# Perceiver layer pair on eight cores: the last batches of the first cross-attention and the sums and quantising of the block weights in another order

### Which function is being tuned?

```python
x = x + L0_xattn(layernorm(x), ctx)          # 16 heads, softmax over 257 keys; ends in @ Wo
x = x + L0_attn(layernorm(x))                # causal, qkv = x @ w_qkv.T, rotary
x = x + L0_ffn(layernorm(x))                 # 32 experts, 4 of them weighted
x = x + L1_xattn(layernorm(x), ctx)          # q, k with rmsnorm
x = x + L1_attn(layernorm(x))                # block attention and gated FFN on ternary weights
x = x + L1_ffn(layernorm(x))                 # weights looked up: w = lut[idx], lut of 16

def _weight_quant(w):                        # L1_attn: qkv_w, o_w, ffn_down_w
    scale = 1.0 / jnp.maximum(jnp.mean(jnp.abs(w)), 1e-05)
    return jnp.clip(jnp.round(w * scale), -1, 1) / scale
```

### Which lines change?

First cross-attention (`masked`): the addition of a projected part to `x` goes behind the division of the next batch (`inverse`); in the last two batches ScalarE takes both halves of the turned probabilities together and ahead of the work for other stages; the last chunk of the look-up has all eight pairs on ScalarE (three were on GpSimd); what is left of the look-up is done before the stage's last addition, no longer at the opening of the self-attention; GpSimd's fifth piece of the split weights goes behind the split context. Second cross-attention: the weights' sums go from heads 8, 9 and 10 of the queries to heads 1, 2 and 4, the means from head 13 to head 7, and nine of now twelve quantising steps (qkv in two halves) go to heads 7 to 15; the three for `o` stay in the batches. The sums wait for three loads, not four.

```diff
     def choose(self, eng, c, k):
...
+        all_scalar = c == self.CHUNKS - 1
+        by_scalar = [v for v in (to, other) if all_scalar or v < self.SCALAR_PAIRS]
+        by_gpsimd = [v for v in (to, other) if not all_scalar and v >= self.SCALAR_PAIRS]
...
@@ xattn_batches, vector
-            if b in PART_AT:
+            if b in PART_AT and not masked:
                 add(0, b - PART_AT[0])
             if meanwhile:
                 meanwhile.vector(eng, b, 1)
             if b + 1 < B:
                 inverse(b + 1)
+            if b in PART_AT and masked:
+                add(0, b - PART_AT[0])
             if meanwhile:
                 meanwhile.vector(eng, b, 2)
         if tail:
             tail().vector_ahead(eng)
+        if masked:
+            for step in meanwhile.steps_left():
+                step(eng)
         add(1, len(PART_AT))
@@ xattn_batches, scalar
         for b in range(B):
+
+            at_once = masked and b >= B - 2
             if b + 1 < B:
                 exps(b + 1)
-            elif b > 0:
+            elif not masked:
                 take_pT(b - 1, 1)
-            if meanwhile:
+            if meanwhile and not at_once:
                 meanwhile.scalar(eng, b, 0)
             if b > 0:
                 take_output(b - 1)
             take_pT(b, 0)
+            if at_once:
+                take_pT(b, 1)
+                meanwhile.scalar(eng, b, 0)
             if meanwhile:
                 meanwhile.scalar(eng, b, 1)
             if closing and b == B - 2:
                 closing().scalar_heads(eng)
-        take_pT(B - 1, 1)
+        if not masked:
+            take_pT(B - 1, 1)
         take_output(B - 1)
+        if masked:
+            for c, v in meanwhile.pairs_left():
+                meanwhile.look_up.scalar_pair(eng, c, v)
@@ Meanwhile
-    PAIRS_BY = (2, 4, 5, 5, 6, 7, 8, 9, 10, 10, 12, 14, 15)
+    PAIRS_BY = (2, 4, 5, 5, 6, 7, 8, 9, 10, 10, 12, 14, 15, 15, 16, 17)
...
+        last = self.look_up.CHUNKS - 1
+        self.pairs = [(c, v) for c in range(self.look_up.EARLY, last) for v in range(self.look_up.SCALAR_PAIRS)]
+        self.pairs += [(last, v) for v in range(self.look_up.PAIRS)]
...
+    def pairs_left(self):
+        return self.pairs[self.PAIRS_BY[-1]:]
+
+    def weight_rest(self, eng, n):
+        eng.wait_ge(self.heads, n + 1)
+        head, rest, raw = self.piece(n)
+        in_pieces(rest_of, eng, 128, raw, head, rest).then_inc(self.rests, 1)
@@ self_attention, gpsimd
         norms.gpsimd_rests(eng)
+        weights.weight_rest(eng, NW - 1)
         tile_root(pl, eng, 1, 1)
-        weights.look_up.gpsimd_pairs(eng, LookUp.CHUNKS - 1)
@@ self_attention, vector
             norm(0)
-            for n, step in enumerate(weights.steps_left()):
-                sums_upto(min(n, 8))
-                step(eng)
             sums_upto(8)
@@ self_attention, scalar
-            for n, (c, v) in enumerate(weights.scalar_pairs_left()):
-                squares_upto(n + 1)
-                weights.look_up.scalar_pair(eng, c, v)
             squares_upto(12)
@@ l1x_queries, vector
-                if h in (8, 9, 10):
-                    ahead().sums(eng, h - 8)
-                if h == 13:
+                if h in (1, 2, 4):
+                    ahead().sums(eng, (1, 2, 4).index(h))
+                if h == 7:
                     ahead().vector_means(eng, ps[:, 5, 0:3])
+                if h >= NH - BlockWeights.WITH_QUERIES:
+                    ahead().quantise_step(eng, h - NH + BlockWeights.WITH_QUERIES)
@@ l1x_queries, tensor
-                if h == 12:
+                if h == 6:
                     ahead().tensor(eng, ps[:, 5, 0:3])
@@ BlockWeights
+    ORDER, WITH_QUERIES = (("qkv", 0, 2), ("qkv", 1, 2), ("down", 0, 1), ("o", 0, 1)), 9
...
-        n = 2 * b + spot // 2
-        if spot == 1 or n >= 3 * len(self.sizes):
-            return
+        n = self.WITH_QUERIES + 2 * b + spot // 2
+        if spot != 1 and n < 3 * len(self.ORDER):
+            self.quantise_step(eng, n)
+
+    def quantise_step(self, eng, n):
...
+        (k, part, parts), step = self.ORDER[n // 3], n % 3
+        j = list(self.sizes).index(k)
+        d = {"qkv": pl.wqkv, "o": pl.wo, "down": pl.wd}[k]
+        c = slice(part * self.sizes[k] // parts, (part + 1) * self.sizes[k] // parts)
+        w = self.loaded[k][:, c]
...
     def sums(self, eng, j):
         if j == 0:
-            eng.wait_ge(self.s["w_in"], 64)
+            eng.wait_ge(self.s["w_in"], 48)
```

More of the change, by code:

```diff
@@ L340, in gpsimd_pairs @@
     def gpsimd_pairs(self, eng, c):
+        assert c < self.CHUNKS - 1
         for v in range(self.SCALAR_PAIRS, self.PAIRS):
@@ L348, in choose @@
         to, other, bit = self.TREE[k]
-        by_scalar = [v for v in (to, other) if v < self.SCALAR_PAIRS]
-        by_gpsimd = [v for v in (to, other) if v >= self.SCALAR_PAIRS]
+        all_scalar = c == self.CHUNKS - 1
+        by_scalar = [v for v in (to, other) if all_scalar or v < self.SCALAR_PAIRS]
+        by_gpsimd = [v for v in (to, other) if not all_scalar and v >= self.SCALAR_PAIRS]
         if by_scalar:
@@ L863, in scalar @@
         now = 2 * b + half
[L864 to L867, removed]
+        for n in range(self.PAIRS_BY[now - 1] if now else 0, self.PAIRS_BY[now]):
+            self.look_up.scalar_pair(eng, *self.pairs[n])
         n = b - (B - self.NW)
@@ L882, in steps_left @@
         return self.steps[self.STEPS_BY[-1]:]
-    def scalar_pairs_left(self):
-        first = self.look_up.EARLY * self.look_up.SCALAR_PAIRS + self.PAIRS_BY[-1]
-        return [divmod(n, self.look_up.SCALAR_PAIRS) for n in range(first, self.look_up.CHUNKS * self.look_up.SCALAR_PAIRS)]
+    def pairs_left(self):
[4 more added lines that the diff above has]
+        in_pieces(rest_of, eng, 128, raw, head, rest).then_inc(self.rests, 1)
     def gpsimd(self, eng):
-        for n in range(self.NW):
+        for n in range(self.NW - 1):
             if n == self.GPSIMD_PAIRS_BEFORE:
                 self.look_up.gpsimd_pairs(eng, self.look_up.WHOLE)
-            eng.wait_ge(self.heads, n + 1)
-            head, rest, raw = self.piece(n)
-            in_pieces(rest_of, eng, 128, raw, head, rest).then_inc(self.rests, 1)
+            self.weight_rest(eng, n)
 class KeyNorms:
@@ L2032, in __init__ @@
         self.queries_made = pl.queries_made
-        self.s = {k: pl.sem(f"bl_{k}") for k in ("w_in", "ahead_in", "split", "wq", "wsummed", "quantised")}
+        self.s = {k: pl.sem(f"bl_{k}") for k in ("w_in", "up_in", "ahead_in", "split", "wq", "wsummed", "quantised")}
     def sync(self, eng):
@@ L2040, in sync @@
             eng.dma_start(self.loaded[k][:, :], ap[f"L1_{k}T"]).then_inc(self.s["w_in"], 16)
-        eng.dma_start(self.up_loaded[:, :, :], ap["L1_upT"]).then_inc(self.s["w_in"], 16)
+        eng.dma_start(self.up_loaded[:, :, :], ap["L1_upT"]).then_inc(self.s["up_in"], 16)
         eng.wait_ge(pl.rows_stored, 16 * GQ)
@@ L2056, in split_up @@
         eng.memset(self.ones[:, :], 1.0).then_inc(s["split"], 1)
-        eng.wait_ge(s["w_in"], 64)
+        eng.wait_ge(s["up_in"], 16)
         in_pieces(leading_bits, eng, 256, self.up_loaded[:, :, :], pl.up[0][:, :, :]).then_inc(s["split"], 1)
@@ L2074, in vector @@
     def vector(self, eng, b, spot):
-        n = 2 * b + spot // 2
-        if spot == 1 or n >= 3 * len(self.sizes):
-            return
+        n = self.WITH_QUERIES + 2 * b + spot // 2
+        if spot != 1 and n < 3 * len(self.ORDER):
+            self.quantise_step(eng, n)
+    def quantise_step(self, eng, n):
         pl, done = self.pl, self.s["quantised"]
-        j, step = divmod(n, 3)
-        k, d = list(zip(self.sizes, (pl.wqkv, pl.wo, pl.wd)))[j]
-        w = self.loaded[k][:, :]
+        (k, part, parts), step = self.ORDER[n // 3], n % 3
[3 more added lines that the diff above has]
+        w = self.loaded[k][:, c]
         if n == 0:
@@ L2092, in vector @@
         else:
-            eng.tensor_scalar(d[:, :, :].rearrange("p a b -> p (a b)"), w, 1.0, None, ALU.min).then_inc(done, 1)
+            eng.tensor_scalar(d[:, :, :].rearrange("p a b -> p (a b)")[:, c], w, 1.0, None, ALU.min).then_inc(done, 1)
     def scalar(self, eng, b, half):
```

### What does the profiler show before the change?

One profiled execution on the slowest core, in us unless ns is written; L12 is line 12 of the kernel. 1 busy time (PEld: TensorE's weight loads), 2 busy tenths in 40 slices (PEclk: granted clock), 3 DMA queues, 4 the chain that ended last, 5 costly groups with the idle time before them and its releaser, 6 DMA issues.

```text
span 495.8 us, 6948 instructions; the slowest of 8 cores (485.7 to 495.8 us)
## 1 busy us (share of the span) xinstructions
PE 404.1 (82%) x2425; PEld 302.3 (61%) x2425; DVE 325.1 (66%) x743; ACT 240.0 (48%) x486; POOL 162.4 (33%) x222
## 2 busy tenths in 40 slices
PE   0799887896979989979887998998977898765686
PEld 0698443473647666666566888987644565533475
DVE  1799899777295868859716666444669953567432
ACT  1678575576366627624525554444356763122120
POOL 1354619457425047920000322117233432110000
PEclk9999897796999989989797999999998999958786
DMA  7993320000013005020019352459113300000000
GB/s 225 315 336 138 127 87 0 1 1 1 0 21 149 2 3 191 1 90 0 1 39 399 115 189 99 170 163 278 24 42 86 87 0 1 0 1 0 1 0 21
DMA packets 8642, 42.20 MB, mean 85 GB/s; under 512 B 2592, under 2 KB 3360, under 8 KB 5664
## 3 DMA queue, kind: packets, MB, share of 16 engines
q1 hardware_dynamic: 8176, 41.37, 24.9%
q10 hardware_dynamic: 432, 0.40, 0.3%
HBM read 40.32 MB, written 1.44 MB: 84 GB/s over the span
## 4 chain that ended last, share of the span: by engine, by line
PE 45%; DVE 31%; ACT 9%; issue 7%; DMA 4%; ACTq 1%; SPq 1%; POOL 1%; DVEq 0%
PE ps L196 8%; PE ps L198 7%; PE ps L197 7%; PE ps L793 5%; DVE lu_pair L359 4%; DVE lut_weights L359 3%; DMA lu_index<-L_idx 3%; PE ps L1933 3%; DVE kn_sums L1000 2%; PE ps L1332 2%; PE ps L782 2%; PE ps L780 2%; DVE l0x_mx L643 1%; DVE l1x_prob L652 1%; PE ps L1649 1%
## 5 line engine op out<-in xcount | busy, mean ns | idle before, releaser
L992 ACT ACTIVATE kn_squares<-ps 128x512 f32<-128x512 f32 (+1 forms) x68 | 40.4, 597 | 24.3 <-PE ps L198 19.8
L1000 DVE TENSOR_REDUCE kn_sums<-kn_squares 128x4 f32<-128x512 f32 (+1 forms) x68 | 42.5, 674 | 8.7 <-ACT kn_squares L992 8.6
L172 POOL TENSOR_TENSOR ex_rest<-ex_loaded,ex_head 128x256 fp32r<-128x256 f32 x36 | 27.8, 798 | 47.3 <-ACT ex_head L1494 46.8
L773 PE MATMUL ps<-ctxT,QO 128*128 128x257 f32 x128 | 37.2, 425 | 1.7 <-DVE l1x_mx L632 1.1
L214 POOL TENSOR_TENSOR rstd_all<-veps_all,minus_half 128x1 f32<-128x1 f32 x12 | 6.8, 570 | 90.7 <-DVE veps_all L208 90.6
L196 PE MATMUL ps<-kn_wk_head,kn_ctx_head 128*128 128x512 f32 (+1 forms) x68 | 30.2, 444 | 3.2 <-ACT kn_squares L992 2.2
L343 POOL TENSOR_SCALAR lu_pair<-lu_low_bit,lu_difference,lu_table 128x536 f32<-128x536 int32 x18 | 21.1, 1177 | 31.8 <-DVE lu_pair L359 31.8
L773 PEld LDWEIGHTS ps<-ctxT,QO 128*128 128x128 f32 x128 | 23.8, 203 | 8.9 <-issue 3.5
L198 PE MATMUL ps<-kn_wk_head,kn_ctx_rest 128*128 128x512 f32 (+1 forms) x68 | 26.9, 395 | 0.0
L197 PE MATMUL ps<-kn_wk_rest,kn_ctx_head 128*128 128x512 f32 (+1 forms) x68 | 26.8, 394 | 0.0
L721 ACT ACTIVATE l0x_prob<-ps,l0x_nb 128x257 f32<-128x257 f32 x32 | 14.9, 472 | 23.5 <-DVE l0x_nb L645 23.3
(11 more groups left out here) (333 smaller groups left out, 1135.9 us busy)
## 6 DMA issues: line engine op xcount, KB each, us to landing
ex_loaded<-L_experts SPq DMA_DIRECT2D x8, 1152.0 KB, 7.1
l1x_rkr<-key_norm_scratch SPq DMA_DIRECT2D x32, 128.5 KB, 2.8
sa_wqkv_loaded<-L_wqkvT SPq DMA_DIRECT2D x1, 2560.0 KB, 30.6
s_wo<-L_Wo SPq DMA_DIRECT2D x1, 2048.0 KB, 20.0
sa_wo<-L_woT SPq DMA_DIRECT2D x1, 2048.0 KB, 7.5
lw_wo<-L_Wo SPq DMA_DIRECT2D x1, 2048.0 KB, 17.6
l1q_wq<-L_WqT SPq DMA_DIRECT2D x1, 2048.0 KB, 7.5
s_wqT<-L_WqT SPq DMA_DIRECT2D x1, 1536.0 KB, 13.4
```

Source lines behind the costliest of these rows:

```text
L172: return eng.tensor_tensor(rest.bitcast(F32R), src, head, ALU.subtract)
L773: eng.matmul(ps[:, g, 0:CS], q, ctxT, start=not masked, stop=True).then_inc(sm["scored"], 1)
L992: eng.activation(self.squares[n % self.RING][0:m, :], self.pl.ps[0:m, self.BANKS[n % 2], :], ACT.Square).then_inc(s["squared"], 1)
L1000: eng.tensor_reduce(self.sums[0:m, c, a * GQ:(a + 1) * GQ], self.squares[n % self.RING][0:m, :].rearrange("p (h d) -> p h d", h=GQ), AX.X, ...
```

### How fast was the old version?

| what | us |
|---|---|
| median of the runs | 501.3 |
| the profiled execution's own time | 497.57 |
| its span on the slowest core | 495.8 |
| TensorE matmul busy | 404.1 (82%) |
| VectorE busy | 325.1 (66%) |
| ScalarE busy | 240.0 (48%) |
| GpSimd busy | 162.4 (33%) |
| chain that ended last | TensorE 45%, VectorE 31%, ScalarE 9%, issue 7%, DMA 4% |

### Did it help?

Change in run time: -2.5%.

The changed kernel takes 489.6 us against 501.25 us beside it, each the median of six executions: about 12 us faster, where 7 us were forecast and 491.3 us was the low end of the range. Without the executions in which both cores of a pair, or a whole die, ran at a markedly lower clock, whose times are left out from here on, the medians are 489.1 and 501.2 us and the ratio is 0.975 (95% interval 0.971 to 0.979).

What follows compares the result with a forecast made beforehand. The prediction took hand-overs, not an engine, to bound the end of the first cross-attention. Terms of 2.5 and 2.9 us (5.4 us) plus net 1.8 us gave 7.2 us, 494.3 us; it predicted 494.5 us, range 491.3 to 498.5.

Steps and rivals of the forecast that it cites:

- Step 1: End of first cross-attention: ScalarE taking both halves at once brings the last products some 3 us earlier, counted as 2.5 us.
- Step 2: Opening of self-attention: without look-up pairs between, key norms take 9.9 not 11.9 us, VectorE's 0.9 us delay goes: 2.9 us.
- left-over steps: End of first cross-attention: the ten look-up steps left fit into the 11.71 us VectorE idles for the last projection.
- Step 3: Second cross-attention: five sixths of the quantising steps leave, 2.5 us back, less 0.7 us lost in the queries: net 1.8 us.
- about 5 us: Second cross-attention: time per batch at which ScalarE and TensorE hold it once VectorE's steps have left.
- the sum of 7.2 us: Whole kernel: 5.4 us from first cross-attention and self-attention opening plus net 1.8 us from second cross-attention and queries, giving 494.3 us.

### Why was the prediction wrong?

The direction was right, the size was not: 7 us were forecast for a change that measured 12 us, and the likeliest time of 494.5 us lay above all six executions of the changed kernel that are compared here (488.2 to 490.5 us). Of the 12 us, 8.5 us are left when all such executions of both kernels are pooled (497.6 and 489.1 us in the middle).

**The main cause of the gain is twofold.** First, every core does less in series. The second cross-attention falls from 64.3 to 60.5 us and its queries from 28.3 to 28.0 us on the median core; with only the sums and quantising steps moved the kernel took 489.2, 497.0 and 497.2 us, with a median core 2.4 to 4.3 us below the 489.4 us of the kernel before. Behind the first cross-attention's last projection the look-up no longer stands between the key norms: 13.5 us to the self-attention's first VectorE operation became 10.6 us on a core at the full clock. Over all executions with a record of the cores the median core went from 489.4 to 483.9 us, 5.5 us: the larger part of the gain.

Second, the time is that of the slowest of eight cores, and that core came nearer to the others. In thirteen executions of the kernel before it lay 1.8 to 9.9 us above the median core, 5.6 us in the middle one; in six of the changed kernel 2.6 to 3.6 us. Part of that arises at the end of the first cross-attention. In three traces with that stage as before, 5 of 22 cores (a pair at 0.81 is not counted) were granted 0.79 to 0.84 of TensorE's clock from 100 to 133 us and began the self-attention's pieces at 149.0 to 151.6 us, against medians of 144.5 to 145.3 us. In six traces of five kernels that changed this stage, 48 cores, the lowest was 0.89 and the latest start 145.9 us. Not all of the excess comes from there. The five late cores ended between 0.1 us below and 10.1 us above the median of their trace, and with matmuls put into TensorE's gaps of the kernel before, where all eight cores were granted 1.00 here and the spread of their time from the last maxima to the first piece fell from 2.8 to 0.8 us, the slowest core still ended 3.6 and 5.3 us above the median. The Trainium skill, "TensorE: Matmul & The Clock Gate" (Part 1, What's actually happening), says that the array's clock is set by how busy TensorE has been; by that filling run, with 33.0 us busy in 33 and a clock of 1.00, the trace agrees.

**Step 1, the last products and the last projection 2.5 us earlier because ScalarE takes both halves at once: wrong, it gained nothing.** The wait of 1.20 us for the second half did go away. But ScalarE's context heads, 2.00 us, which had stood between the halves, now stand ahead of the last batch: TensorE waits 2.29 us and not 0.78 us for that batch's first half, and 1.50 us and not 0.87 us for the output ahead of the projection, as other work of ScalarE stands there too. On cores at the full level the projection starts no earlier (120.3 to 121.9 us on six cores before, 121.6 to 123.2 us on four after), and with the order of the halves put back in the changed kernel the first of these waits is 0.82 us and the kernel took 487.7 us. The step was also priced on the profile's slowest core, at the lower level there: its two matmuls of 512 columns took 2.08 us where a core at the full level needed 1.13 us, and VectorE idled 11.71 us for the projection where such a core shows 7.88 us.

**Step 2, 2.9 us from the look-up leaving the self-attention: right**, 13.5 to 10.6 us on every core. The left-over steps did not quite fit into VectorE's wait; the addition behind them starts about 1.2 us after the projection's end (131.50 us against 130.33 us), and the 10.6 us contain this.

**Step 3, 2.5 us from the second cross-attention less 0.7 us in the queries: mis-sized.** It was 3.8 us and a gain of 0.2 us (28.26 to 28.03 us on the median core), 4.0 us and not 1.8 us. The batches that lost their steps go from 28.6 us for five to 24.8 us. Five batches at the "about 5 us" that the forecast itself gave would have been 3.6 us off and not 2.5 us. And the sums cost the heads nothing in the end, as VectorE waited for TensorE's products between the heads: for the copies of the queries 7.9 us in all before and still 5.0 us after.

**What was left out: the slowest core.** The sum was made for one core and put the spread of the cores at nothing. A time that is a maximum over eight cores also moves with their spread: its excess over the median core went from 5.6 us to about 3.2 us between the middle executions, some 2.4 of the pooled 8.5 us. How the rest of the first comparison's 12 us divides is not known, as the cores of the kernel before were not recorded there.

That the sum of 7.2 us lies near the 5.5 us of the median core is partly luck: step 1 was too high by its 2.5 us, step 3 too low by 2.2 us. (And 501.3 us less 7.2 us is 494.1 us, not 494.3 us.)

**What stays open.** Why some cores fall to the lower level for long ahead of the last projection, and which part of the change prevents it, is not settled. The five late cores have two things in common that none of the other 17 has. They had been at the lower level shortly before, and TensorE then stood idle for 2.03 to 2.72 us, and not 0.78 us, for ScalarE's half ahead of the last but one batch's products. Core 5 and core 2 of the kernel before, windows view:

```profile
95.00:100.00 5.00, 4.20 (x9) 2.31 (x10) 4.89 (x11) 1.72 (x6) 2.54 (x4) 0.66 0.00 0
...
95.00:100.00 5.00, 4.44 (x17) 3.21 (x18) 4.89 (x11) 1.71 (x5) 2.29 (x4) 1.00 0.01 3
```

and timeline, core 5 first:

```profile
114.82 1.10 PE L780 MATMUL ps<-l0x_pT,l0x_ctx 128*128 128x512 f32 x2 [2.03 <-ACT l0x_pT L709]
...
113.34 1.10 PE L780 MATMUL ps<-l0x_pT,l0x_ctx 128*128 128x512 f32 x2 [0.78 <-ACT l0x_pT L709]
```

In the changed kernel, too, some cores are at the lower level around 95 to 100 us, but there the idle time ahead of these products is 0.78 us on all of them, and a later fall lasts at most 7 us, where it was 10 us or more. That the one leads to the other was not tried by itself, and idle time alone is not enough: the 2.29 us ahead of the last batch stand on cores that keep 1.00 as well. The runs with the addition moved alone (492.9 and 493.9 us) and with it taken out of the changed kernel (486.3 and 487.5 us) do not tell, as in their traces no core was low around 95 to 100 us.

On the first chip the kernel before took 501.0 to 501.3 us in four executions without a record of the cores, in all others 493.0 to 500.9 us (497.6 us in the middle of thirteen); why that chip drew the upper end each time is not settled.

### What carries over to other kernels?

Before a wait is priced from the profile of the slowest core, look at the granted clock of that stretch and at the same rows of a median core: at the lower level the same matmuls took 2.08 us and not 1.13 us here, and the wait behind them showed 11.71 us and not 7.88 us. A kernel's time on eight cores has two parts, what the median core does and how far the slowest lies above it, and a change can move both (here by some 5.5 and 2.4 us). When a wait is taken away, follow the work that stood in it: here the 2.00 us of context heads only made the next batch wait. Steps with no deadline near can go where their engine waits for another in every round, as the block weights' steps did among the queries' heads: in the first batches of the second cross-attention 4.8 us of VectorE's work vanished and the stage gave 3.8 us back.

### What did the runs show of the hardware that was not expected?

VectorE's choosing copies and GpSimd's subtractions both took longer once the look-up moved beside them. Timeline of core 2 after:

```profile
114.23 0.76 DVE L361 COPY_PREDICATED lu_pair<-lu_late_bit,lu_pair 128x536 f32<-128x536 uint8 x1
...
121.69 8.12 POOL L172 TENSOR_TENSOR kn_ctx_rest<-ctxT,kn_ctx_head 128x257 fp32r<-128x257 f32 x8
...
125.82 1.08 DVE L361 COPY_PREDICATED lut_weights<-lu_late_bit,lu_pair 128x536 f32<-128x536 uint8 x1
```

and of the kernel before, core 5:

```profile
122.85 5.55 POOL L172 TENSOR_TENSOR kn_ctx_rest<-ctxT,kn_ctx_head 128x257 fp32r<-128x257 f32 x8
```

The same eight subtractions took 5.55 us beside an idle VectorE and 8.12 us beside the copies, and a copy 1.08 us beside them and 0.76 us without. What this cost the kernel was not measured by itself. The Trainium skill, "SBUF — State Buffer" (Who interferes with whom), says that VectorE and GpSimd share one pair of ports under an exclusive lock; the slowing of both in this trace agrees with it.
